# Order of the second chunk's releases, and of one closing tile, in a fused mixture-of-experts kernel

### What is the reference?

```python
def _gemma_mlp(x, gate_w, up_w, down_w):
    g = jnp.einsum('bsh,hi->bsi', x, gate_w)
    u = jnp.einsum('bsh,hi->bsi', x, up_w)
    return jnp.einsum('bsi,ih->bsh', jax.nn.gelu(g, approximate=True) * u, down_w)
...
x = x + moe(x, cond_8)          # shared expert plus top 2 of 8, inner size 1024
x = x + (x @ W_base.T + b_base + lora(x, cond_8))
x = x + (x @ mixture_1(cond_8) + bias)
x = x + (x @ mixture_2(cond_8) + bias)
```

### What does the change do?

At the start ScalarE takes both gelus of chunk 1 before the last split of the x sums, and it rounds the weights of chunk 3 inside chunk 2. VectorE makes both hidden products of chunk 1 before the fourth x sum, takes the last x split behind the low parts of chunk 1, and does the low part of chunk 3's weights and the choice of experts inside chunk 2, behind the recombination. At the end, the tile of batch 0 that was multiplied in chunk 45 moves behind chunk 47's loop body; now two tiles of batch 0 stand ahead of the down products of the last chunk (before, one) and one stands behind them, as before. The closing banks are exchanged to fit.

```diff
-FINAL_AT = (44, 45)
+FINAL_AT = (44,)
...
-        early_banks = bank_y[0], bank_x
-        final_banks = bank_z, bank_y[1], bank_y[0], bank_x
+        early_banks = bank_y[0], bank_x, bank_y[0]
+        final_banks = bank_z, bank_y[1], bank_x, bank_y[0]
...
 # ScalarE
             gelu_step(1, 0)
-            split_sum(0, 3)
+            gelu_step(1, 1)
             down_high(1)
             hidden_high(1, 0)
-            gelu_step(1, 1)
-            gate_up_high(3)
             hidden_high(1, 1)
 
             for c in range(PLAIN, ALL):
                 seed_y(c)
-                if c > PLAIN:
+                if c == PLAIN:
+                    split_sum(0, 3)
+                else:
                     hidden_high(c - 1, 1)
                     hidden_high(c - 1, 0)
                 take_t0(c)
                 take_p5(c)
+                if c == PLAIN:
+                    gate_up_high(3)
                 gelu_step(c, 0)
...
             for n in range(KT * HALVES):
-                if n % KT == 0:
-                    final_result(KT + n // KT, early_banks[n // KT])
+                if n == 0:
+                    final_result(1, early_banks[0])
+                    final_result(2, early_banks[1])
+                if n == KT:
+                    final_result(3, early_banks[2])
                 x1_high(1, *X1_ORDER[n])
...
 # VectorE
             gate_up_low(2)
+            hidden_step(1, 0)
+            hidden_step(1, 1)
             x_sum(0, 3)
             split_sum(0, 2)
-            hidden_step(1, 0)
-            split_sum(0, 3)
-            (choice of experts: pick, pick_safe)
+            hidden_low(1, 1)
             down_low(1)
             hidden_low(1, 0)
-            hidden_step(1, 1)
-            gate_up_low(3)
-            hidden_low(1, 1)
+            split_sum(0, 3)
...
                 recombine(c)
-                if PLAIN + 2 <= c + 2 < ALL:
+                if c == PLAIN:
+                    gate_up_low(3)
+                if c + 2 < ALL:
                     gate_up_low(c + 2)
+                if c == PLAIN:
+                    choose_experts()
...
 # TensorE
             down(ALL - 2, 0, (1,))
-            final_tile(early_banks[0], 0, 0, 0).then_inc(aux_mm, 1)
+            final_tile(early_banks[0], 0, 1, 1).then_inc(aux_mm, 1)
+            pe.wait_ge(gelu_done[0], ALL)
+            final_tile(early_banks[1], 0, 0, 0).then_inc(aux_mm, 1)
             down(ALL - 1, 1)
             down(ALL - 1, 0)
-            final_tile(early_banks[1], 0, 0, 1).then_inc(aux_mm, 1)
+            pe.wait_ge(final_out, 2)
+            final_tile(early_banks[2], 0, 0, 1).then_inc(aux_mm, 1)
```

More of the change, by code:

```diff
@@ L716, in router_weights, with choose_experts @@
                 step(dve.scalar_tensor_tensor(top_w[:], top_w[:], 1.0 - scale, top_scaled[:], ALU.mult, ALU.add))
+            def choose_experts():
+                for b in range(BATCHES):
+                    dve.max_index(pick[:, b, :], top[:, b, :], logits[:, b, :]).then_inc(pick_found, 1)
+                dve.wait_ge(pick_found, BATCHES)
+                dve.tensor_scalar(pick_safe[:], pick[:], float(EXPERTS - 1), None, ALU.min).then_inc(pick_done, 1)
             dve.memset(zeros[:], 0.0).then_inc(zeros_done, 1)
```

### Where does the old version spend its time?

How to read it: one execution, slowest core, us unless ns; L and a number is a source line. 1 busy time by engine, 2 the same in 40 slices (tenths; PEclk the granted TensorE clock), 3 DMA queues, 4 the chain that set the end, 5 groups by cost and what they waited for, 6 DMA issues and landing times.

```text
span 393.4 us, 5868 instructions
## 1 busy us (share of the span) xinstructions
PE 386.4 (98%) x1724; PEld 317.8 (81%) x1724; DVE 316.4 (80%) x501; ACT 259.3 (66%) x471; POOL 81.3 (21%) x148
## 2 busy tenths in 40 slices
PE   8989999999999999999999999999999999999996
PEld 4868888888888888888888888888888888888875
DVE  5978888889889888888978888998997777666653
ACT  6666756677776765775677667567676666565644
POOL 0434311311221221221131122113112211110000
PEclk9999999999999999999999999999999999999999
DMA  6931212222222132231221113222111111100103
GB/s 191 331 108 42 80 42 67 62 88 67 60 89 67 52 124 67 69 107 42 68 80 42 40 49 99 69 67 82 40 40 55 57 53 41 42 13 14 68 27 133
DMA packets 19711, 28.83 MB, mean 73 GB/s; under 512 B 2656, under 2 KB 9184, under 8 KB 19680
## 3 DMA queue, kind: packets, MB, share of 16 engines
q1 hardware_dynamic: 19248, 27.93, 22.8%
q10 hardware_dynamic: 432, 0.53, 0.4%
HBM read 26.36 MB, written 2.10 MB: 72 GB/s over the span
## 4 chain that ended last, share of the span: by engine, by line
PE 92%; DVE 3%; DMA 1%; ACT 1%; issue 1%; SPq 0%
PE acc L812 11%; PE gate L814 11%; PE gate L812 11%; PE gate L813 11%; PE acc L814 11%; PE acc L813 11%; PE up_even L812 5%; PE up_even L814 5%; PE up_even L813 5%; PE up_odd L814 4%; PE up_odd L812 4%; PE up_odd L813 4%; DMA x<-xT 1%; DVE h_low L599 1%; DVE xb_low L548 1%
## 5 line engine op out<-in xcount | busy, mean ns | idle before, releaser
L389 ACT ACTIVATE gelu<-gate 128x512 f32<-128x512 f32 x96 | 58.3, 607 | 56.1 <-PE gate L814 56.1
L334 POOL TENSOR_TENSOR gu_raw<-gu_raw 128x256 f32<-128x256 f32 x46 | 34.4, 749 | 260.4 <-DVE h_low L599 243.2
L812 PE MATMUL acc<-h_high,dn_high 128*128 128x512 f32 x192 | 74.9, 390 | 0.4 <-DVE h_low L599 0.4
L812 PE MATMUL gate<-xb_high,gu_high 128*128 128x512 f32 x190 | 74.0, 389 | 0.9 <-ACT gelu L389 0.9
L813 PE MATMUL acc<-h_high,dn_low 128*128 128x512 f32 x192 | 74.8, 389 | 0.0
L814 PE MATMUL acc<-h_low,dn_high 128*128 128x512 f32 x192 | 74.7, 389 | 0.0
L814 PE MATMUL gate<-xb_low,gu_high 128*128 128x512 f32 x190 | 73.9, 389 | 0.0
L813 PE MATMUL gate<-xb_high,gu_low 128*128 128x512 f32 x190 | 73.9, 389 | 0.0
L605 DVE TENSOR_TENSOR gate<-gate,t 128x512 f32<-128x512 f32 x46 | 32.2, 699 | 34.2 <-ACT p L425 34.2
L570 DVE TENSOR_TENSOR gu_low<-gu_raw,gu_high 128x896 fp32r<-128x896 f32 (+1 forms) x48 | 51.6, 1076 | 0.4
L374 ACT CAST gu_high<-gu_raw 128x896 fp32r<-128x896 f32 x46 | 44.4, 964 | 0.0
(11 more groups left out here) (154 smaller groups left out, 673.1 us busy)
## 6 DMA issues: line engine op xcount, KB each, us to landing
gu_raw<-w_gate_up SPq DMA_DIRECT2D x48, 256.0 KB, 2.7
dn_raw<-w_down SPq DMA_DIRECT2D x48, 128.0 KB, 2.1
g<-mix SPq DMA_DIRECT2D x16, 256.0 KB, 3.0
x<-xT SPq DMA_DIRECT2D x2, 512.0 KB, 6.6
outT<-y SPq DMA_DIRECT2D x4, 256.0 KB, 2.2
x<-xT ACTq DMA_DIRECT2D x2, 256.0 KB, 4.3
x<-xT SPq DMA_DIRECT2D x2, 256.0 KB, 4.6
m<-masks SPq DMA_DIRECT2D x1, 512.0 KB
```

The source lines that it names most:

```text
L334: step(pool.tensor_tensor(gu_raw[:, s, E1:E3 + 1, :], gu_raw[:, s, U1:G0 + 1, :], gu_raw[:, s, U0:U0 + 1, :].to_broadcast([P, 2, P]), ALU. ...
L389: act.activation(gelu[:, t, :], (bank_x, bank_z)[t][:], ACT.Gelu_apprx_tanh).then_inc(gelu_done[t], 1)
L812: pe.matmul(out, w_high, v_high, start=start, stop=False, skip_group_check=True)
```

### How fast was the old version?

| what | value |
|---|---|
| median time | 395.51 us |
| the profiled execution's own time | 395.17 us |
| its span | 393.4 us |
| TensorE (PE) busy | 386.4 us, 98% |
| VectorE (DVE) busy | 316.4 us, 80% |
| ScalarE (ACT) busy | 259.3 us, 66% |
| GpSimd (POOL) busy | 81.3 us, 21% |
| granted TensorE clock | 0.999 |
| one gelu, ACT L389 | 607 ns |
| one product of gelu and up, DVE L595 | 748 ns |
| one `h_low` part, DVE L599 | 694 ns |
| one `gu_low` part, DVE L570 | 1076 ns |
| one `gu_high` part, ACT L374 | 964 ns |

### What was expected?

TensorE, 98% busy, was taken to bound the kernel, so only its gaps could be won: 2.4 - 0.4 + 0.6 = 2.6 us, giving 392.9 us, range 392.1 to 394.2.

### Did it help?

The kernel now needs 0.54% less time.

The kernel after the change takes 393.28 us, the median of six runs (392.92 to 393.8), against 395.69 us for six runs of the kernel before (395.2 to 396.74). The ratio is 0.9946 with a 95% interval of 0.9932 to 0.9959, so it is faster by about 2.1 us, with an interval of 1.6 to 2.7 (the two medians lie 2.4 us apart). The profiled execution took 392.92 us (span 391.1); before it took 395.17 (span 393.4).

The account below looks back on a forecast made before the run.

Parts of the forecast that it names:

- 2.4 us won at the start of chunk 2: Chunk 2's start: TensorE's waits of 1.03 and 1.16 us should go, plus about 0.2 us of slower passes.
- 0.4 us given back in chunk 3: Chunk 3: second half's low part comes at 30.4 us where TensorE wants it at 30.0, a new wait.
- 0.6 us won at the end: At the end: TensorE's 0.60 us wait for a low part is filled by a moved tile of six passes.
- ScalarE's queue: Chunk 2's second gap, 1.16 us: seed copy queues behind the gelu, a weight rounding and a hidden rounding.
- GpSimd's sums of chunk 4 to end at 25.46 us: Ahead of chunk 3's new wait: sums come from a transfer the change does not speed up, ending at 25.46 us.
- not at 26.6: Start of chunk 3: would now come at 26.6 us instead of 29.0.
- The rival of a slower kernel: Chunk 2's deferred work crowds VectorE; chunk 3 waits over 3 us, about 396.3 us; chance of slower by over 0.5% 0.04.

### Why was the prediction right, and where its sizes were off?

The prediction was 392.9 us, from 2.4 us won at the start of chunk 2, 0.4 us given back in chunk 3 and 0.6 us won at the end. Measured were 393.28 us and a ratio of 0.9946, about 2.1 us faster. Direction, place and range held. One term, the time given back, was too small.

**The main cause.** TensorE is busy 98% of the time, so with its work unchanged the kernel can be shortened only at its gaps. The change closed the two gaps of chunk 2, in which TensorE waited 0.87 us for a bank that the second gelu of chunk 1 had not yet emptied, and 1.00 us for the seed copy (ScalarE's copy of a first product into the bank in which the next ones are added up). With the slower pass after each they cost 2.34 us and now cost nothing. With the start of the change alone the kernel took 393.91 us against 395.25, ratio 0.9959 (interval 0.9946 to 0.9973).

The two gaps had different makers, as the timeline of the kernel before shows (ScalarE, then VectorE):

```profile
20.09 0.60 ACT L389 ACTIVATE gelu<-gate 128x512 f32<-128x512 f32 x1
...
22.21 0.62 ACT L395 CAST h_high<-hidden 128x512 fp32r<-128x512 f32 x1 [0.69 <-DVE hidden L595]
...
21.50 0.68 DVE L595 SCALAR_TENSOR_TENSOR hidden<-gelu,up_even 128x512 f32<-128x512 f32 x1
```

The gelu was late on ScalarE. The seed copy, at 22.74, came behind a rounding for which ScalarE sat idle 0.69 us, waiting for VectorE's second hidden product. Its gelu had ended at 20.69, but VectorE began the product only at 21.50, behind two low parts, and the product reads the very bank that the seed copy fills. The prediction laid this gap to ScalarE's queue (the gelu, a weight rounding, a hidden rounding) and didn't name VectorE's. The change moves the hidden product forward too, so the size came out. No run moves the gelu or the hidden product by itself, so how the 2.4 us divide between the two moves is not shown.

**The start: right.** The prediction gave 2.4 us for the two gaps of chunk 2. From the first pass of chunk 2 to the first of chunk 3 it was 9.88 us before (19.12 to 29.00) and is 7.48 us after (18.89 to 26.37), which is 33 passes at the pitch of 0.227 us: 2.40 us won.

**The end: right by the trace.** The prediction gave 0.6 us for the idle time in front of the last chunk's down products, which a closing tile moved there now fills. The step was 0.83 us before and is 0.22 after, and with the slower pass behind it 0.68 us is won. With the end of the change alone the time was 394.79 against 395.25 us, ratio 0.9992 (0.9982 to 1.0003): this agrees with half a microsecond and doesn't prove it; the trace of that run shows the gap gone.

**The time given back: in the right place, but too small.** The prediction put one new wait of 0.4 us in chunk 3, on the low part behind the deferred weight parts and the choice of experts. It measured 0.70 us with its slower pass, and a second one of 0.32 us stands in chunk 4: 1.02 in place of 0.4. The step that was too small is this sum: the prediction added durations as each engine has them alone. By deferring VectorE's low parts of chunk 3's weights, the change put them and the next ones beside GpSimd's sums. One low part then took 1.49 us where 1.08 is usual, and a hidden product 0.98 where 0.69 is. The kernel before already had such a case: chunk 4's first sum took 1.04 us beside a VectorE low part (23.10 to 23.78 us), and 0.74 after the change. With GpSimd's sums of chunk 5 held back, and nothing else changed, the awaited low part began at 28.81 us rather than 29.57, the second low part took 1.09 us, the hidden product 0.69, and chunk 3's wait was gone. With GpSimd's preparation of the later layers put off, two router products (VectorE's small products for the weights of the experts) took 0.49 us in place of 1.03 and chunk 4's step was gone. The 1.02 us are those of the profiled execution, the fastest of the six of this kernel (392.92 against a median of 393.28); in the profiled run with the start of the change alone the same two chunks lost 1.4 us.

Two errors of the other sign nearly cancel. The prediction took GpSimd's sums of chunk 4 to end at 25.46 us, as before, and they ended at 24.81, since their transfer landed 0.35 us sooner and the first sum took 0.74 us in place of 1.04. Chunk 3, on the other hand, began at 26.37 and not at 26.6. From the predicted wait: 0.4 - 0.65 + 0.23 + 0.70 (the two lengthened instructions) = 0.68, near the 0.62 that the step shows over the pitch.

**How the two engines slow each other.** In the trace of the whole change the one that comes second ends a little less than its own usual time behind the other's end, as if it had waited. GpSimd's sum that began at 24.77, beside a low part running to about 25.76, ended at 26.36, 0.6 us behind that low part (0.74 is usual). The next low part began at 25.82 and ended at 27.31, 0.95 us behind that sum (1.08 is usual). The Trainium skill, page "SBUF — State Buffer", section "Who interferes with whom", states that a VectorE instruction with two inputs in SBUF contends with a GpSimd instruction that reads SBUF. The Trainium skill, page "SBUF — State Buffer", section "🎯 Summary: rules for kernel authors", states that in this case the second one to issue fully blocks until the first finishes. The trace agrees: the low part (1.49 us) and the product of gelu and `c` (0.98 us), both with two inputs in SBUF, were lengthened beside GpSimd's sums, while a VectorE sum of a PSUM bank and an SBUF tile kept its usual time beside chunk 4's first sum on GpSimd (22.99 to 23.73 us), which kept its 0.74 as well:

```profile
22.99 0.70 DVE L610 TENSOR_TENSOR gate<-gate,t 128x512 f32<-128x512 f32 x1 [0.35 <-ACT p L425]
```

The router products, with one tile and one factor per partition as inputs, were lengthened as well; the runs show only that the lengthening went away when GpSimd had nothing to do beside them.

**The rival of a slower kernel** had the deferred parts crowd VectorE so that more than 3 us of new waits come up. Its price of 396.3 us doesn't follow from 3 us of waits, which would only undo the 3.0 us won (395.5); it needs 3.8. The crowding is real and cost 1.02 us in the profiled run. How much depends on when the transfer of chunk 4's weights lands: in the profiled run with only GpSimd's preparation of the later layers put off, it came 1 us later and there was a further wait of 0.9 us. This may be part of why the runs of the changed kernel spread from 392.92 to 393.8 us, but the unprofiled runs show no waits, so that stays open.

### What carries over to other kernels?

Where TensorE waits for a bank, look at what its emptying instruction queues behind, and what that in turn waits for: here a gelu of 0.6 us stood behind a split that waited for a VectorE sum, and a seed copy behind a hidden product that VectorE took late. Taking both as soon as their inputs were done, with less urgent work behind them, won 2.4 us at that place with no work removed. Before work is deferred on VectorE, look at what GpSimd does in the stretch it moves into, and charge the overlap, as the durations of the rows hold only for their old neighbours. An independent piece of the bottleneck engine's work that is saved for a place where it must wait anyway costs nothing, as the closing tile of 1.36 us did ahead of the last down products.

### What did the runs show that was not expected?

A collision shows in the trace as longer instructions, not as idle time of the engine that is held up: one sum of GpSimd took 0.46 us alone, and 1.19 and 1.40 us beside VectorE. It also moves. In the trace of the whole change a sum of GpSimd began 0.11 us ahead of VectorE's low part and delayed it; with the start of the change alone the two began together and the sum took 1.41 us. With the choice of experts taken earlier, VectorE's hidden products began at 27.72 us, in the place of 27.73, because that sum was caught (1.40 us); against the run in which it was caught too they came 0.60 us earlier. Two traces can so differ by more than the edit between them. Last, a gap at the start of a kernel swallows luck: the profiled run with the end of the change alone reached chunk 2 0.53 us earlier than the kernel before, and the gap there was 0.29 us longer.
